# Row sums from a column of ones in V, and scores and turns alternating, in the cross-attention of a fused perceiver kernel

**Trace summary.** One profiled execution on the slowest core, in us unless ns is written; L12 is line 12 of the kernel. 1 busy time (PEld: TensorE's weight loads), 2 busy tenths in 40 slices (PEclk: granted clock), 3 DMA queues, 4 the chain that ended last, 5 costly groups with the idle time before them and its releaser, 6 DMA issues.

```text
span 265.4 us, 6067 instructions; the slowest of 8 cores (261.6 to 265.4 us)
## 1 busy us (share of the span) xinstructions
PE 252.5 (95%) x2334; PEld 170.8 (64%) x2334; DVE 217.2 (82%) x457; ACT 214.5 (81%) x457; POOL 147.9 (56%) x168
## 2 busy tenths in 40 slices
PE   4999999999999999999999899999999999999995
PEld 4863564555565565655555577787777778866494
DVE  4648785999999999788976989998999899846483
ACT  2678769798998999999977999999999999805262
POOL 3139567999985445654000169699689688110043
PEclk9999899999998999999999999999999999999999
DMA  6979618213522333220000423123403300000000
GB/s 121 251 239 277 226 15 287 83 59 101 152 87 80 93 120 107 81 79 12 0 1 2 151 87 121 15 106 121 119 2 119 122 2 0 4 1 2 0 5 5
DMA packets 7950, 22.94 MB, mean 86 GB/s; under 512 B 1185, under 2 KB 2162, under 8 KB 7922
## 3 DMA queue, kind: packets, MB, share of 16 engines
q1 hardware_dynamic: 7922, 22.57, 27.3%
HBM read 22.53 MB, written 0.03 MB: 85 GB/s over the span
## 4 chain that ended last, share of the span: by engine, by line
PE 64%; DVE 20%; ACT 10%; POOL 3%; issue 2%; DMA 1%; DVEq 0%; POOLq 0%
PE ps L490 57%; DVE unit_s L1344 9%; ACT arena L1699 7%; PE ps L493 6%; DVE arena L964 3%; POOL arena L339 2%; ACT arena L1499 1%; DVE nmax L1347 1%; DVE q_lo L972 1%; POOL rstd L345 1%; DMA arena<-in_patch_lens 1%; DVE x L972 1%; DVE stats L989 0%; DVE yT L1002 0%; ACT arena L1664 0%
## 5 line engine op out<-in xcount | busy, mean ns | idle before, releaser
L490 PE MATMUL ps<-arena 128*128 128x512 f16 (+8 forms) x1200 | 138.0, 272 | 0.7 <-POOL arena L339 0.5
L1499 ACT ACTIVATE arena<-ps 128x512 f16<-128x512 f32 (+5 forms) x191 | 106.5, 571 | 18.2 <-PE ps L490 10.2
L490 PEld LDWEIGHTS ps<-arena 128*128 128x128 f16 (+3 forms) x1200 | 79.4, 102 | 44.7 <-issue 5.5
L339 POOL TENSOR_TENSOR arena<-arena 128x512 f16<-128x512 f32 (+1 forms) x64 | 70.6, 1117 | 14.3 <-ACT arena L1499 11.0
L964 DVE TENSOR_TENSOR arena<-ps,arena 64x512 f16<-64x512 f32 (+3 forms) x107 | 71.4, 673 | 8.3 <-ACT arena L1499 6.6
L1344 DVE TENSOR_REDUCE unit_s<-ps 128x1 f32<-128x512 f32 (+1 forms) x48 | 40.0, 865 | 2.1 <-PE ps L490 1.0
L972 DVE SCALAR_TENSOR_TENSOR arena<-ps,arena 128x512 f16<-128x512 f32 (+1 forms) x52 | 33.2, 664 | 5.1 <-ACT arena L1499 5.0
L1699 ACT ACTIVATE arena<-ps,nmax 128x1024 f32<-128x1024 f32 x32 | 35.7, 1115 | 1.3 <-DVE nmax L1347 0.6
L493 PEld LDWEIGHTS ps<-cst,arena 128*128 128x128 f32 x265 | 31.1, 141 | 8.2 <-ACT arena L1699 1.0
L493 PE MATMUL ps<-cst,arena 128*128 128x128 f32 x265 | 35.4, 274 | 0.6 <-ACT arena L1699 0.5
L339 POOL TENSOR_TENSOR arena<-wq_sb,arena 128x512 f16<-128x512 f32 x16 | 18.6, 1160 | 28.5 <-ACT wq_sb L1499 28.5
(11 more groups left out here) (226 smaller groups left out, 283.1 us busy)
## 6 DMA issues: line engine op xcount, KB each, us to landing
arena<-in_w SPq DMA_DIRECT2D x16, 512.0 KB, 3.3
arena<-in_w SPq DMA_DIRECT2D x8, 768.0 KB, 4.8
arena<-in_ctxT SPq DMA_DIRECT2D x4, 512.0 KB, 8.3
arena<-in_Wkv SPq DMA_DIRECT2D x2, 512.0 KB, 9.3
arena<-in_Wkv SPq DMA_DIRECT2D x1, 1024.0 KB, 9.4
arena<-in_k_w SPq DMA_DIRECT2D x1, 512.0 KB, 6.4
arena<-in_v_wT SPq DMA_DIRECT2D x1, 512.0 KB, 10.5
wq_sb<-in_Wq SPq DMA_DIRECT2D x1, 512.0 KB, 4.8
```

Of the source, the lines that this page charges most:

```text
L339: return pool.tensor_tensor(o, a, b, ALU.subtract)
L490: return pe.matmul(o, lhsT, rhs, start=start, stop=stop, **k)
L1499: return act.activation(o, i, ACT.Copy, scale=scale)
```

**Starting point.**

| what | us |
|---|---|
| device time, median of 3 runs (lowest, highest) | 265.76 (265.18, 265.79) |
| the profiled execution: its time, its slowest core's span | 267.12, 265.4 |
| spans of the 8 cores in it | 261.6 to 265.4 |
| the same core: PE, DVE, ACT, POOL busy | 252.5, 217.2, 214.5, 147.9 |
| cross-attention's exponentials, first and last start | 147.1, 226.6 |
| start of the last head's first exponential | 225.01 |
| start of the statistics of the cross-attention's output | 235.16 |
| readout of a row sum on ScalarE, median of 32 | 0.198 |
| exponential of 128 x 1024, median of 32 | 1.115 |
| copy of 128 x 512 from PSUM on ScalarE, mean of 41 | 0.596 |
| maximum of 128 x 1024, of 128 x 512, on VectorE | 1.225, 0.686 |
| granted TensorE clock from 147 to 265 us | 1.00 |

**Task.**

```python
# x: (4, 128, 128), context: (4, 2048, 256), HEADS, DH = 16, 64
q = split_heads(x @ Wq)                    # 16 heads of 64
k, v = split(context @ Wkv)                # 2048 rows each
k = concat(null_k, k); v = concat(null_v, v)
sim = einsum('bhid,bhjd->bhij', q * DH ** -0.5, k)
attn = softmax(sim)                        # over 2049 columns, float32
out = einsum('bhij,bhjd->bhid', attn, v)
out = layernorm(merge_heads(out) @ Wout) * ln_scale + ln_bias
```

**Change tried.** V's high half gets 65 columns for each head, the last a one, and its low half is kept apart. P V becomes three matmuls for each chunk: high P with 65 columns, high P with the 64 low columns of V, low P with the 65 columns. The row sum of heads 0 to 13 comes from that column; heads 14 and 15 still have sums read out by ScalarE. The exponential runs in three pieces (512, 512, 1024 columns). TensorE alternates one bank of scores and one group of turns for the first two banks. ScalarE instead of VectorE takes the product of a head out of its bank, VectorE's low halves of groups 2 and 3 move behind the following maximum, and P V of head 14 moves ahead of the last two groups of turns. The last two heads are scaled straight from their banks.

```diff
-        v3 = [at(64 + 32 * i, [NCH, 8, 2 * DH3], F16) for i in range(2)]
+        v3 = [at(64 + 32 * i, [NCH, 8 * (2 * DH3 + 2)], F16) for i in range(2)]
+        v3_hi = [v[:, :, 0:8 * (DH3 + 2)].rearrange("p c (h d) -> p c h d", h=8) for v in v3]
+        v3_lo = [v[:, :, 8 * (DH3 + 2):].rearrange("p c (h d) -> p c h d", h=8) for v in v3]
...
+        EXP_PARTS = (slice(0, 1), slice(1, 2), slice(2, 4))
...
+                    for v in v3_hi:
+                        step(pool.memset(v[:, :, :, DH3:], 1.0))
...
             def scores3(u, j):
-                if j % 2 == 0 and u >= 1:
-                    pe.wait_ge(sem("exp_done"), 2 * (u - 1) + j // 2 + 1)
+                if j < 3 and u >= 1:
+                    pe.wait_ge(sem("exp_done"), n_exp(u - 1, j))
...
+                    n = DH3 + 1 if u < HEADS_A else DH3
                     for c in range(4 * g, 4 * g + 4):
-                        mm(bank(bk, 0, 2 * DH3), pT_hi[u % 2][:, c, :], v3[u // 8][:, c, u % 8, :], start=(c == 0),
-                           stop=False, skip_group_check=True)
-                        last = mm(bank(bk, 0, DH3), pT_lo[u % 2][:, c, :], v3[u // 8][:, c, u % 8, 0:DH3], start=False,
-                                  stop=(c == NCH - 1), skip_group_check=True)
+                        v_hi, v_lo = v3_hi[u // 8][:, c, u % 8, 0:n], v3_lo[u // 8][:, c, u % 8, :]
+                        mm(bank(bk, 0, n), pT_hi[u % 2][:, c, :], v_hi, start=(c == 0), stop=False, skip_group_check=True)
+                        mm(bank(bk, 0, DH3), pT_hi[u % 2][:, c, :], v_lo, start=False, stop=False, skip_group_check=True)
+                        last = mm(bank(bk, 0, n), pT_lo[u % 2][:, c, :], v_hi, start=False, stop=(c == NCH - 1),
+                                  skip_group_check=True)
...
-            for u in range(H3):
-                if u + 1 < H3:
-                    scores3(u + 1, 0)
-                    scores3(u + 1, 1)
+            for u in range(H3 - 1):
+                scores3(u + 1, 0)
                 p_turn(u, 0)
+                scores3(u + 1, 1)
                 p_turn(u, 1)
-                if u + 1 < H3:
-                    scores3(u + 1, 2)
-                    scores3(u + 1, 3)
+                scores3(u + 1, 2)
+                scores3(u + 1, 3)
                 p_turn(u, 2)
                 p_turn(u, 3)
...
+            p_turn(H3 - 1, 0)
+            p_turn(H3 - 1, 1)
+            pv(H3 - 2)
+            p_turn(H3 - 1, 2)
+            p_turn(H3 - 1, 3)
...
-            def head(u):
+            def normalise():
+
+                heads = slice(0, HEADS_A)
+                tt(zat[:, 0:HEADS_A * DH3].rearrange("p (h d) -> p h d", h=HEADS_A), zx[:, :, 0:DH3],
+                   bc(den3[:, heads], 2, DH3), ALU.mult).then_inc(sem("z3_ready"), 1)
+
+            def normalise_late(u):
 
                 dve.wait_ge(sem("pv_ps"), u + 1)
-                dve.tensor_reduce(z_of(u), bank(7 if u < H3 - 1 else 3, 0, 2 * DH3).rearrange("p (a d) -> p d a", a=2),
-                                  AX.X, ALU.add).then_inc(sem("o_head"), 1)
+                return ts(z_of(u), bank(PV_BANK(u), 0, DH3), den3[:, u:u + 1], ALU.mult, 1.0 / LIFT_4, ALU.mult)
...
             for u in range(H3):
+                if u >= 2:
+                    pT_low(u - 2, 2)
+                    pT_low(u - 2, 3)
                 row_max(u)
...
+            def head(u):
+
+                act.wait_ge(sem("pv_ps"), u + 1)
+                copy(zx[:, u, :], bank(7, 0, DH3 + 1)).then_inc(sem("o_head"), 1)
...
             for u in range(H3):
+                if u >= 1:
+                    pT_high(u - 1, 3)
                 exp3(u, 0)
+                exp3(u, 1)
+                if u == 0:
+                    fill(1)
+                exp3(u, 2)
...
-                for g in range(3):
-                    pT_high(u, g)
+                pT_high(u, 0)
+                pT_full(u)
+                if 2 <= u < H3 - 1:
+                    head(u - 2)
+                pT_high(u, 1)
+                pT_high(u, 2)
```

More of the change, by code:

```diff
@@ L88, in perceiver_kernel @@
         KB = 256
-        arena = sb("arena", [128, 184 * KB])
+        arena = sb("arena", [128, 185 * KB])
         def at(kb, shape, dt=F32):
             words = int(np.prod(shape)) * (2 if dt in (F16, BF16) else 4) // 4
-            o = int(kb * KB)
+            o = int(kb * KB) + (KB // 2 if kb >= 96 else 0) + (KB // 2 if kb >= 128 else 0)
             v = arena[:, o:o + words]
@@ L116, in perceiver_kernel @@
         wide = sb("wide", [128, W_END])
+        HEADS_A = H3 - 2
+        zx = q_hh[:, :, :].rearrange("p h s -> p (h s)").bitcast(F32)[:, 0:HEADS_A * (DH3 + 1)]\
+            .rearrange("p (h d) -> p h d", d=DH3 + 1)
         ident, causal = cst[:, M_IDENT:M_IDENT + 128], cst[:, M_CAUSAL:M_CAUSAL + 128]
@@ L128, in perceiver_kernel @@
         sel = sb("sel", [128, 3, E1])
-        rT_sb = sb("rT_sb", [128, 3 * S])
+        rT_sb = sb("rT_sb", [128, S])
         rank_t = sb("rank_t", [128, E2, E2])
@@ L136, in perceiver_kernel @@
         nsim0 = unit_s[:, :, 3]
-        sums3, den3 = sb("sums3", [128, 2, H3]), sb("den3", [128, H3])
+        sums3, den3 = sb("sums3", [128, 2, 3]), sb("den3", [128, H3])
         p03, p03T = sb("p03", [128, H3]), rT_sb[0:H3, 0:S]
@@ L176, in perceiver_kernel @@
         o_wT_nat, o_wT = at(127.25, [D]), at(183, [D])
+        r1T = at(94.5, [3 * S])
         v1 = at(182, [K1, H1, 2 * DK1], F16)
@@ L259, in q_halves, with PV_BANK @@
             return slice(2 * (first + skip) + r, 2 * (first + pairs), 2), bank(bk, skip * S, (pairs - skip) * S), pairs - skip
+        def PV_BANK(u):
+            return 7 if u < H3 - 1 else 3
         def turn_bank(t):
             return 4 + t % 3 if t < 4 * H3 - 1 else 0
-        HEADS_A = H3 - 2
         SPREAD_AT, DOWN_LAG, TAIL5 = 2, 4, 2
@@ L275, in n_max, with n_exp @@
             return u + 1 + (u == H3 - 1)
+        EXP_PARTS = (slice(0, 1), slice(1, 2), slice(2, 4))
+        def n_exp(u, j):
+            return 3 * u + min(j, 2) + 1
         def n_low(u, g):
@@ L446, in _ @@
                     pool.memset(q_lo[:].rearrange("p h s -> p (h s)").bitcast(F32), 0.0).then_inc(sem("q_lo_zero"), 1)
+                if e == 11:
+                    pool.wait_ge(sem("wn_ready"), 1)
+                    for v in v3_hi:
+                        step(pool.memset(v[:, :, :, DH3:], 1.0))
                 if e == 5:
@@ L508, in keep_clock @@
                 for _ in range(count):
-                    mm(bank(bk), ident_h[:], q_hh[:, 0:4, :].rearrange("p h s -> p (h s)"))
+                    mm(bank(bk), ident_h[:], q_lo[:, 4:8, :].rearrange("p h s -> p (h s)"))
             last_in = {}
@@ L636, in _ @@
             for s in range(K1):
-                last = mm(bank(5, 256 + s * S, S), rT_sb[0:E1, s * S:(s + 1) * S], rT_sb[0:E1, 2 * S:3 * S])
+                last = mm(bank(5, 256 + s * S, S), r1T[0:E1, s * S:(s + 1) * S], r1T[0:E1, 2 * S:3 * S])
             last.then_inc(sem("g_ps"), 1)
@@ L752, in p_turn @@
                 t = 4 * u + g
[L753 to L757, removed]
+                if g < 3:
+                    pe.wait_ge(sem("exp_done"), n_exp(u, g))
+                if 3 <= t < 4 * H3 - 1:
                     before = t - 3
@@ L764, in p_turn @@
                     pe.wait_ge(sem("q3_ready"), t + 2)
-                else:
+                elif t == 2:
                     pe.wait_ge(sem("tile_lo"), NFILL)
@@ L770, in p_turn @@
                 last.then_inc(sem("pT_ps"), 1)
-            PV_BANK = lambda u: 7 if u < H3 - 1 else 3
             def pv(u, quarters=range(4)):
@@ L816, in _ @@
                     last.then_inc(sem("nvW_ps"), 1)
-                elif u < H3 - 1:
-                    pv(u - 1, range(0, 4))
+                else:
+                    pv(u - 1)
+            p_turn(H3 - 1, 0)
[3 more added lines that the diff above has]
+            p_turn(H3 - 1, 3)
             PROJ = bank(2, 0, D)
@@ L836, in _ @@
             last.then_inc(sem("oT_ps"), 1)
-            pv(H3 - 2, range(0, 4))
             pv(H3 - 1, range(3))
@@ L845, in _ @@
             pe.wait_ge(sem("oT_ready"), 2)
-            for f in range(2, 6):
+            for f in range(2, 4):
                 project(f)
@@ L849, in _ @@
             turn_out(1, 0, 7).then_inc(sem("oT_ps"), 1)
-            project(6)
+            for f in range(4, 7):
+                project(f)
             pe.wait_ge(sem("oT_ready"), 3)
@@ L1101, in fill @@
                     else:
-                        v = v3[p][:, j, :, :]
-                        ins = tt(v[:, :, DH3:], bk.rearrange("p (h d) -> p h d", h=8), v[:, :, 0:DH3], ALU.subtract)
+                        ins = tt(v3_lo[p][:, j], bk.rearrange("p (h d) -> p h d", h=8), v3_hi[p][:, j, :, 0:DH3], ALU.subtract)
                     ins.then_inc(sem("tile_lo"), 1)
@@ L1356, in _ @@
             z_of = lambda u: zat[:, u * DH3:(u + 1) * DH3]
-            def head(u):
-                dve.wait_ge(sem("pv_ps"), u + 1)
```

(61 more changed lines are left out.)

**Forecast.** The prediction took a loop of dependences as the old bound (5.15 us a head) and TensorE's own work as the new one (about 4.9). Sum: 265.8 - 3.4 (heads) - 1.0 (end) = 261.4 us, range 260.0 to 263.4.

**Effect.** Change in run time: -1.2%.

The changed kernel takes 262.46 us (262.0 to 262.71) where the kernel before took 265.49 beside it: 3.03 us less, ratio 0.9879 with a 95% interval of 0.9864 to 0.9893. The forecast was 261.4 us, 4.4 less; about two thirds of that gain came.

The account below looks back on a forecast made before the run.

Parts of the forecast that it names:

- 48 matmuls cost about what 32 did: P V of each cross-attention head: 48 matmuls were to take 1.43 us, against 1.4 for the 32 before.
- the mean of 44 ns: Pitch of the 32 P V matmuls before (1.4 / 32); kept for 48 matmuls, P V would take 2.1 us.
- The fear of 271 us: Strongest opposite case: P V at 2.1 us, period 5.56, time about 271 us; slower was given a chance of 0.07.
- TensorE's own work as the new bound: Cross-attention heads: scores and turns 3.45 us plus P V 1.43 were to set the period, about 4.9 us.
- The mis-sized term: Start of each head's loop: first scores need only a 512-column exponential without readout, about 0.6 us instead of 1.21.
- the number of heads: Cross-attention: about 14 heads were each to save 0.24 us, 3.4 us in all.
- the end: From the last head's first exponential to the output's statistics: about 9.2 us instead of 10.15, 1.0 us less.
- filling a wait: At the end, P V of head 14 was to fill TensorE's wait for the last exponential; part of the 1.0 us.
- The saved reduction: At the end, the last reduction plus a scaling was to become one operation; part of the 1.0 us.

**Why the prediction was right, and where it overshot.**

**Main cause.** The heads of the cross-attention ran in a loop of waits: first exponential with its readout, two banks of scores, turns and maxima, next exponential, 5.155 us. The change cuts the loop twice, by dropping the readouts and by the new order. With both, the first scores start 0.75 us after the start of the exponential instead of 1.26, as they wait for 512 columns and no readout. Taking back the new order alone (exponential in two pieces, scores and turns in pairs) put the period at 5.065 us and the kernel at 264.38 us; making only the reordering, in the kernel before, gave 5.083 and 264.82; both cuts together give 4.965 and 262.46, against 265.49 to 265.66 for the kernel before beside these runs. Row sums from a column of ones are worth 0.09 us a head by themselves, the order 0.07, both 0.19: with three readouts kept, the reordered loop still holds one of them and 0.03 us more for its last scores. The smaller pieces and the alternation were not tried apart. The Trainium skill says on its page "Perfetto Trace Analysis", section "Optimizing Scalar/DVE Operations", that where ScalarE or VectorE is not saturated but leaves bubbles on other engines, breaking up instructions may let work be completed sooner. By that rule the three pieces help; the traces agree, with 0.07 us a head for pieces and order together while each piece still paid its readout, where TensorE's weight load had sat idle for 0.29 us before the first scores.

**Right: 48 matmuls cost about what 32 did.** The forecast priced P V at 1.43 us from 64-column matmuls elsewhere in the trace, instead of carrying over the mean of 44 ns. With one group of turns moved ahead, so that TensorE waits least, the 48 take 1.44 us, 30 ns each with their weight loads; as recorded, the group takes 1.60 us where the 32 took 1.52. The fear of 271 us, from 48 matmuls at 44 ns, did not come true, since that mean mixed 128 and 64 columns. The page "TensorE: Matmul & The Clock Gate" of the Trainium skill, section "Wait — 56ns, not 53.3ns?", has the start-to-start time at the full clock as N / 2.4 GHz plus about 2.5 ns. An estimate from it is 29.2 ns at 64 columns and 29.6 at 65, 1.41 us for the 48; the traces agree within 0.03 us, at a granted clock of 1.00.

**Wrong: TensorE's own work as the new bound.** The forecast let the next exponential start 4.8 us after this one and had TensorE's work, 4.9, take over. That work is at most 4.92 us, so its size was right, but the next exponential starts 4.965 us after this one. Leaving out the product with V's low half took 16 of the 48 matmuls out of each head and changed the period by nothing: 4.965. The bound is a second loop, seen in the chain of that kernel: exponential to scores 0.75 us, scores and three groups of turns 3.24, ScalarE's last two high halves up to the next exponential 0.98. The mis-sized term is mainly the exponential of 512 columns: taken as about 0.6 us, it is 0.70 and the scores start 0.05 later. Moving the third group of turns ahead of the last scores, with no other change, brought the period to 4.916 us. That is 0.05 us and not the 0.43 by which the group moved, because the last high half also waits for the fourth group of turns, which stayed where it was. Size of the miss: 0.24 us a head was forecast, 0.19 came.

**Wrong: the number of heads.** "About 14" heads were to gain. 12 steady ones did and the last step gained 0.1; the first two steps took 11.57 us before and 11.60 after. With 0.05 us a head this makes 2.4 us instead of 3.4.

**Half right: the end.** 1.0 us was forecast from filling a wait and from one operation less, 9.2 us from the last head's first exponential to the output's statistics. It takes 9.49 (220.88 to 230.37), against 10.15 before. Counted from the last maximum, where the heads' periods end, 0.57 came (10.34 us before, 9.77 after). With P V of head 14 put back at the end it takes 10.68 us, so filling the wait gives 0.91 and all that else differs from the kernel before costs 0.34. With the old order put back it takes 10.23: the new order has a part in the end's gain that the forecast did not name. The saved reduction gives nothing: the last group of P V's matmuls is recorded to end at 232.95 us before and 228.13 after, and the statistics start 2.21 and 2.24 us later. Two of the output projections, which used to run before the last turn, now stand behind it, and the product with the null column's values starts 0.9 us after that turn instead of 0.4; that this is where the reduction's 0.3 us went was read from the traces and not tried by itself.

The range of 260.0 to 263.4 held the result because the sum's terms all had the right sign; three of them were too large: the gain of a head by 0.05 us (0.6 over 12 heads), the number of heads (0.4) and the end (0.4). Together that is the 1.4 us between the forecast and the measured time.

**What to carry to other kernels.**

Where engines hand work round in a loop, list every loop and its length, not only the busiest engine: here one of 5.155 us was cut, the next was 4.965, and the sum of TensorE's work was at most 4.92, so shortening one of them pays only down to the next. A short piece of an instruction must be priced by a row of its own kind; half of a long one (1.115 / 2 = 0.56 us), or a copy of the same width (0.60), is too little for what took 0.70. And an engine that the trace shows as gapless can still be waiting: take some of its work away and see whether the period follows.

**What the runs showed of the hardware.**

- A matmul's recorded time can cover a wait. The group of 48 matmuls is recorded as 1.60 us in three kernels in which the next matmul started 1.44, 1.48 and 1.58 us after the group's start; TensorE counted as 26.00 of 26 us busy in the kernels whose heads took 4.965 and 5.065 us alike. Read such waits from differences of starts.
- Reading out a row sum shows as 0.2 us but occupies ScalarE for 0.09 (exponentials of 512 columns start 0.66 us apart with it). In the loop the readouts cost 0.09 us a head with the old order and 0.12 with the new.
- An exponential of 1024 columns takes 1.115 us and one of 512 takes 0.70: halving it leaves 63%. From the two, an estimate is that about 0.28 us of the recorded time do not depend on the columns (2 x 0.70 - 1.115).
